# Attention scores on one head's 64 rows instead of two heads' 128, in a fused attention and FFN kernel

**Profiler page.** One profiled execution on the slowest core, in us unless ns is written; L12 is line 12 of the kernel. 1 busy time (PEld: TensorE's weight loads), 2 busy tenths in 40 slices (PEclk: granted clock), 3 DMA queues, 4 the chain that ended last, 5 costly groups with the idle time before them and its releaser, 6 DMA issues.

```text
span 149.4 us, 2666 instructions; the slowest of 8 cores (145.6 to 149.4 us)
## 1 busy us (share of the span) xinstructions
PE 127.4 (85%) x1004; PEld 68.9 (46%) x1004; DVE 89.6 (60%) x155; ACT 82.0 (55%) x148; POOL 80.7 (54%) x67
## 2 busy tenths in 40 slices
PE   7379679696988997999790699999989969999992
PEld 2034132233622232125220335866668437999881
DVE  0255868967898779669899939531333930354211
ACT  0301588899899599859764268867132320433300
POOL 8183590509609999200089996299995720005600
PEclk9999978999999999999999569999999999999999
DMA  4899999532256835199870000000000000001011
GB/s 97 183 347 286 312 318 339 226 108 75 88 108 184 320 117 171 41 267 304 235 318 0 0 4 2 0 4 0 0 0 4 0 0 4 0 4 70 2 40 35
DMA packets 6861, 17.24 MB, mean 115 GB/s; under 512 B 960, under 2 KB 2496, under 8 KB 6848
## 3 DMA queue, kind: packets, MB, share of 16 engines
q10 hardware_dynamic: 3024, 9.71, 20.6%
q1 hardware_dynamic: 3824, 7.36, 15.5%
HBM read 16.00 MB, written 1.05 MB: 114 GB/s over the span
## 4 chain that ended last, share of the span: by engine, by line
PE 58%; DVE 20%; DMA 9%; ACT 6%; issue 3%; POOL 1%; SPq 1%; POOLq 1%
PE ff_ps L290 17%; PE pv_ps L398 10%; DVE maxima L650 7%; PE mx_ps L379 5%; DMA cin<-in_ctxt 5%; PE st_ps L363 5%; DMA q_st<-max_row 4%; PE mx_ps L306 3%; DVE cin L698 3%; PE st_ps L306 2%; DVE cin L696 2%; ACT w_up L579 2%; ACT k_st L518 2%; DVE cin L693 2%; PE ff_ps L379 2%
## 5 line engine op out<-in xcount | busy, mean ns | idle before, releaser
L650 DVE TENSOR_REDUCE maxima<-mx_ps 128x1 f32<-128x512 f32 x43 | 28.9, 685 | 10.9 <-PE mx_ps L379 10.8
L536 ACT ACTIVATE probs<-st_ps 128x512 f32<-128x512 f32 x43 | 25.0, 606 | 7.8 <-PE st_ps L363 7.6
L379 PE MATMUL mx_ps<-k_st,q_st 128*128 128x512 f16 x60 | 20.5, 392 | 5.9 <-DVE maxima L650 5.0
L772 POOL TENSOR_TENSOR stage_b<-split,stage_b 128x512 f16<-128x512 f32 x8 | 9.7, 1215 | 17.2 <-ACT stage_b L493 17.0
L290 PEld LDWEIGHTS ff_ps<-xT,w_up 128*128 128x128 f16 x256 | 15.5, 99 | 5.6 <-issue 4.2
L398 PE MATMUL pv_ps<-probs,v_sb 128*32 128x512 f32 x128 | 17.9, 633 | 0.0
L363 PE MATMUL st_ps<-q_st,k_st 128*128 128x512 f16 x43 | 16.8, 391 | 1.0 <-DMA q_st<-max_row 0.5
L290 PE MATMUL ff_ps<-xT,w_up 128*128 128x128 f16 x256 | 17.2, 222 | 0.0
L290 PEld LDWEIGHTS ff_ps<-xT,w_gate 128*128 128x128 f16 x256 | 14.7, 98 | 2.4 <-issue 1.4
L290 PE MATMUL ff_ps<-xT,w_gate 128*128 128x128 f16 x256 | 15.5, 219 | 0.0
L618 DVE SCALAR_TENSOR_TENSOR hu<-split,ff_ps 128x512 f32<-128x512 f32 x8 | 5.5, 686 | 16.1 <-ACT split L499 16.1
(11 more groups left out here) (137 smaller groups left out, 227.4 us busy)
## 6 DMA issues: line engine op xcount, KB each, us to landing
stage_a<-in_wup ACTq DMA_DIRECT2D x8, 512.0 KB, 13.7
stage_b<-in_wgate ACTq DMA_DIRECT2D x8, 512.0 KB, 3.6
stage_a<-in_wdown SPq DMA_DIRECT2D x8, 512.0 KB, 6.5
xin<-in_x SPq DMA_DIRECT2D x2, 256.0 KB, 6.9
w_gate<-in_rotary ACTq DMA_DIRECT2D x2, 256.0 KB, 8.9
w_gate<-in_select SPq DMA_DIRECT2D x1, 512.0 KB, 10.4
k_st<-k_scr SPq DMA_DIRECT2D x6, 64.0 KB, 2.3
q_st<-q_scr SPq DMA_DIRECT2D x6, 64.0 KB, 2.4
```

Source lines behind the costliest of these rows:

```text
L379: mm = MM(mx_bank(m)[:, :], q_st[b][:, a, P * j:P * j + P], k_st[b][:, 2 * a + hh, :], start=True, stop=True)
L536: A(probs[:, prob_slot(s), :], st_bank(s)[:, :], ACT.Exp, scale=1.0 / (SHIFT * float(HD) ** 0.5)).then_inc(exp_done, 1)
L650: V.reduce_max(maxima[:, col:col + 1], mx_bank(m)[:, :], axis=AX.X).then_inc(mx_done, 1)
L772: G.tensor_tensor(hid[n // 4][:, tiles, 1, :], hb[:, n % 2, :].rearrange("p (e r) -> p e r", e=4), hid[n // 4][:, tiles, 0, :], ALU.subtra ...
```

**Old kernel.**

| what | value |
|---|---|
| time, median of 3 runs | 151.92 us (151.16 to 153.04) |
| the profiled execution | 151.25 us, span of its slowest core 149.4 us |
| PE, DVE, ACT, POOL busy | 127.4, 89.6, 82.0, 80.7 us |
| chain that ended last | PE 58%, DVE 20%, DMA 9%, ACT 6% |

**Computes.**

```python
# x, ctx: (16, 128 channels, 512 tokens); 8 heads of 16 channels
q = rotary(split_heads(Wq @ layernorm(x) + bq))
k = rotary(split_heads(Wk @ ctx + bk))
v = split_heads(Wv @ ctx + bv)
p = softmax(q @ k.T / sqrt(16))                 # 512 x 512 for each head
x = x + tanh(g_xattn) * (Wo @ merge_heads(p @ v) + bo)
# FFN on rows of 512, weights rounded to -1, 0, 1 times mean(|w|)
h = silu(layernorm(x) @ ternary(W_up).T) * (layernorm(x) @ ternary(W_gate).T)
out = x + tanh(g_ffn) * (h @ ternary(W_down).T)
```

**Modification.** Score and maxima matmuls take the 64 rows of one head, in k_st as in q_st, and k_st is laid out by pairs of heads, without zero rows. So one ScalarE move fills a pair of heads where two did, and fewer rows are set by GpSimd. The maxima are turned into rows in fp32 by a matmul with the identity, and the scaling by 1/SHIFT, an instruction of its own before, moves into the copy out of PSUM. A small VectorE addition makes the one bias column. The slot tables stay.

```diff
-        q_st, k_st = both("q_st", [P, PAIRS, SEQ], f16), both("k_st", [P, HEADS, SEQ], f16)
+        q_st, k_st = both("q_st", [P, PAIRS, SEQ], f16), both("k_st", [P, PAIRS, SEQ], f16)
...
-                    MM(st_bank(s)[:, :], k_st[b][:, 2 * a + hh, P * j:P * j + P], q_st[b][:, a, :],
+                    rows = slice(64 * hh, 64 * hh + 64)
+                    MM(st_bank(s)[:, :], k_st[b][rows, a, P * j:P * j + P], q_st[b][rows, a, :],
...
-                        mm = MM(mx_bank(m)[:, :], q_st[b][:, a, P * j:P * j + P], k_st[b][:, 2 * a + hh, :],
+                        mm = MM(mx_bank(m)[:, :], q_st[b][rows, a, P * j:P * j + P], k_st[b][rows, a, :],
...
-                    pe.wait_ge(max16_done, p + 1)
-                    TR(misc16[0:8, 0:P], max16[:, 8 * p:8 * p + 8], ident16[:, :]).then_inc(misc_ready, 1)
+                    pe.wait_ge(mx_done, 8 * p + 8)
+                    MM(misc[0:8, 0:P], maxima[:, 8 * p:8 * p + 8], ident, start=True, stop=True).then_inc(misc_ready, 1)
...
-                for hh in range(2):
-                    A(k_st[0][:, 2 * a + hh, :], ps[0][:, :], ACT.Identity, bias=krow_sb[hh],
-                      scale=half_sb[hh]).then_inc(sel_moved, 1)
+                if a == 0:
+                    act.wait_ge(krow_set, 1)
+                A(k_st[0][:, a, :], ps[0][:, :], ACT.Identity, bias=krow_sb[:, :]).then_inc(sel_moved, 1)
...
+            dve.wait_ge(first_loaded, 16)
+            V.tensor_tensor(krow_sb[:, :], krow_parts[0], krow_parts[1], ALU.add).then_inc(krow_set, 1)
...
-                    if m % 8 == 7:
-                        p = m // 8
-                        dve.wait_ge(mx_done, m + 1)
-                        V.tensor_scalar(max16[:, 8 * p:8 * p + 8], maxima[:, 8 * p:8 * p + 8], 1.0 / SHIFT, None,
-                                        ALU.mult).then_inc(max16_done, 1)
...
-                    V.tensor_copy(max_row[p % 2][:, :], misc16[0:8, 0:P]).then_inc(misc_done, 1)
+                    V.tensor_scalar(max_row[p % 2][:, :], misc[0:8, 0:P], 1.0 / SHIFT, None, ALU.mult).then_inc(misc_done, 1)
...
-            set_rows([(k_st, (64, P), 0, 2, 0.0), (k_st, (0, 64), 1, 2, 0.0), (k_st, (32, 64), 0, 2, TWO_MINUS_SHIFT)])
+            set_rows([(k_st, (32, 64), TWO_MINUS_SHIFT), (k_st, (96, P), TWO_MINUS_SHIFT)])
...
-            set_rows([(k_st, (96, P), 1, 2, TWO_MINUS_SHIFT), (q_st, (32, 64), 0, 1, 0.0), (q_st, (96, P), 0, 1, 0.0)])
+            set_rows([(q_st, (32, 64), 0.0), (q_st, (96, P), 0.0)])
```

More of the change, by code:

```diff
@@ L44 @@
 FIRST_SLOT = -LEAD
-LAST_SLOT = SLOTS + 10
+LAST_SLOT = SLOTS + 12
 FFN_SLOT = SLOTS - LEAD
@@ L147, in flamingo_block @@
         th, hb = (split[:, 1024 * i:1024 * (i + 1)].rearrange("p (n t) -> p n t", n=2) for i in range(2))
-        q_st, k_st = both("q_st", [P, PAIRS, SEQ], f16), both("k_st", [P, HEADS, SEQ], f16)
+        q_st, k_st = both("q_st", [P, PAIRS, SEQ], f16), both("k_st", [P, PAIRS, SEQ], f16)
         abs_up = [w_up[:, 1024 * c:1024 * (c + 1)] for c in range(8)]
         abs_gate = [hu[:, 512 * (c % 4):512 * (c % 4 + 1)].bitcast(f16) for c in range(8)]
-        abs_down = [k_st[0][:, 2 * c:2 * c + 2, :].rearrange("p a t -> p (a t)") for c in range(4)]
+        abs_down = [t[:, 2 * c:2 * c + 2, :].rearrange("p a t -> p (a t)") for t in (k_st[0], q_st[0]) for c in range(2)]
         probs = sb("probs", [P, RING, SEQ])
@@ L162, in flamingo_block @@
         bk_sb, bkr_sb, bq_sb, bqr_sb, bo_sb = (one[:, c:c + 1] for c in (C_BK, C_BKR, C_BQ, C_BQR, C_BO))
-        half_sb, krow_sb = ([one[:, c + hh:c + hh + 1] for hh in range(2)] for c in (C_HALF, C_KROW))
+        krow_parts, krow_sb = [one[:, C_KROW + hh:C_KROW + hh + 1] for hh in range(2)], sb("krow", [P, 1])
         wv_sb, wo_sb, bv_sb, ident = (two[:, c:c + CH] for c in (C_WV, C_WO, C_BV, C_ID))
@@ L166, in flamingo_block @@
         ones, warm = sb("ones", [P, P]), nc.const_aps.tensor(1.0, (P, 1), mybir.dt.bfloat16)
-        maxima, max16 = sb("maxima", [P, SLOTS]), sb("max16", [P, SLOTS], f16)
+        maxima = sb("maxima", [P, SLOTS])
         max_row = [sb(f"max_row{i}", [8, P], f16) for i in range(2)]
@@ L207, in flamingo_block @@
         st_loaded = sem("st_loaded")
-        mx_ready, mx_done, max16_done, row_done = (sem(n) for n in ("mx_ready", "mx_done", "max16_done", "row_done"))
+        mx_ready, mx_done, krow_set = (sem(n) for n in ("mx_ready", "mx_done", "krow_set"))
         row_loaded = [sem(f"row_loaded{i}") for i in range(2)]
@@ L340, in select_pair @@
                     else:
-                        pe.wait_ge(sel_moved, (2, 4)[a - 2])
+                        pe.wait_ge(sel_moved, (1, 2)[a - 2])
                     pe.wait_ge((k_high, q_high)[is_q], 1)
@@ L357, in _ @@
                     if s == 0:
-                        pe.wait_ge(sel_moved, 11)
+                        pe.wait_ge(sel_moved, 7)
                     if s == FIRST_IN_MX:
@@ L371, in _ @@
                         pe.wait_ge(sel_q0_moved, 1)
-                    if b == 0 and m % 8 < 2:
-                        pe.wait_ge(sel_moved, 3 * a + 2 if a else m + 1)
+                    if b == 0 and m % 8 == 0:
+                        pe.wait_ge(sel_moved, 2 * a + 1)
                     if m == TILES:
@@ L417, in _ @@
                     pe.wait_ge(xn_done, b + 1)
-                    pe.wait_ge(sel_moved, 10)
+                    pe.wait_ge(sel_moved, 6)
                     MM(pv_ps[:, :], wq_sb, xn[b][:, :], start=True, stop=True).then_inc(q_ready, 1)
@@ L434, in _ @@
                     if p == 0:
-                        pe.wait_ge(ident_done, 1)
-                        pe.wait_ge(sel_moved, 5)
-                    pe.wait_ge(max16_done, p + 1)
-                    TR(misc16[0:8, 0:P], max16[:, 8 * p:8 * p + 8], ident16[:, :]).then_inc(misc_ready, 1)
+                        pe.wait_ge(second_loaded, 16)
+                        pe.wait_ge(sel_moved, 3)
+                    pe.wait_ge(mx_done, 8 * p + 8)
+                    MM(misc[0:8, 0:P], maxima[:, 8 * p:8 * p + 8], ident, start=True, stop=True).then_inc(misc_ready, 1)
                 if s in OT:
@@ L460, in _ @@
                     take_misc(("xT", b))
+                    if b == 0:
+                        pe.wait_ge(ident_done, 1)
                     pe.wait_ge(x_split, 2 * (b + 1))
@@ L784, in set_rows @@
             def set_rows(rows):
-                for t, r, h0, step_h, value in rows:
-                    words = t[1][:, :, :].bitcast(f32)[r[0]:r[1], h0::step_h, :]
+                for t, r, value in rows:
+                    words = t[1][:, :, :].bitcast(f32)[r[0]:r[1], :, :]
                     G.memset(words, value).then_inc(rows_set, 1)
@@ L860, in through_scratch @@
                         r = 64 * hh + HD * i
-                        heads = slice(hh, None, 2) if st is k_st else slice(None)
-                        sp.dma_start(st[1][r:r + HD, heads, :],
+                        sp.dma_start(st[1][r:r + HD, :, :],
                                      scr[l, :, :].rearrange("(a hh c) t -> hh c a t", hh=2, c=HD)[hh]).then_inc(st_loaded, 16)
             load_row(0)
-            sp.wait_ge(rows_set, 6)
+            sp.wait_ge(rows_set, 4)
             through_scratch(k_hl, k_st, k_scr, k_high, k_low, k_written, (0, 0, 1))
```

**Outcome.** New time over old: 1.033, so slower.

The changed kernel takes 157.2 us (median of 4 runs), against 152.24 us for the kernel before on the same chip: a ratio of 1.033, 95% interval 1.024 to 1.042, so slower. The profiled execution took 157.34 us, with a span of 155.5 us on its slowest core. Runs in which the cores of one die ran at a lower clock are left out of the ratios.

The account below looks back on a forecast made before the run. The prediction took ScalarE to bound the kernel where the change acts first, and TensorE alone the FFN tail. Gains of 1.8 (moves), 0.8 (maxima scaling) and 0.8 (overlap) summed to 3.4 us, giving 148.5 us, range 144.5 to 153.5.

Parts of the forecast that it names:

- the FFN from about 90 us on: FFN tail, from about 90 us: TensorE alone and unchanged by the change, so no term in the sum.
- the lower clock: Attention stage: TensorE granted its lower clock, eight P·V groups and score matmuls cost some 9 us, about 157 us; slower chance 0.18.
- the moves into k_st: Before the first exponential: three dropped ScalarE moves on the path, 0.72 us each, 2.2 us, counted as 1.8 us gain.
- the scaling of the maxima: Rows of maxima: fp16 scaling goes, replaced by scaling in an existing copy out of PSUM; 0.8 us gain over eight rows.
- matmuls on different halves: Neighbouring slots: one slot's maxima matmul can overlap the next's score matmul; gain capped by busy ScalarE at 0.8 us.

**Why the prediction was wrong.**

The prediction was 148.5 us, in a range of 144.5 to 153.5; the kernel took 157.2 us, 3.3% longer than before. The main cause of the loss is that the score and maxima matmuls take 64 rows: with nothing but the 128 rows put back (each score tile then sums two heads), the changed kernel took 151.0 us, 0.988 of the kernel before. The 6.2 us between 151.0 and 157.2 have two parts: a price for each switch between 64-row and 128-row matmuls, and more time at the lower of TensorE's two clock levels (1.2 GHz in place of 2.4). How the loss divides between them is not firm.

- **Missed: the change of form between matmuls, from 64 rows to 128 and back.** The prediction put this at nothing: it said that the FFN from about 90 us on was TensorE alone and unchanged. It looked at the end, which is indeed the same (33.3 us from the first down tile, before and after), and passed over slots 50 to 63, where one score tile stands among FFN tiles of 128 rows. There a 64-row matmul does not share its time with the next weight load, as a 128-row one did: 0.88 us from one score tile to the next instead of 0.66. Fourteen tiles at 0.2 us are 2.8 us; the stretch from the first FFN tile to the first down tile grew by 2.6 us on average, from 28.7 to 31.4. With 64 rows in these slots alone the kernel took 152.9 us, 1.9 more than with 128 everywhere (3.0 by the shortest run of each), and the stretch 30.9 us. TensorE is the bound in this stretch (busy for 28.3 of 29 us from 84 us on, before), so the loss goes straight to the end. The kernel before had shown a like gap: where its P·V strips follow a 128-row matmul, their weight load starts 0.31 us after that matmul and not together with it.
- **Named but put down as unlikely: the lower clock.** The prediction had this as its strongest way to the other side, with 157 us, and gave slower by over 2% a chance of 0.18. Time at the lower clock rose from 10.7 to 23.5 us per core. But it did not come where the prediction put it, in eight P·V groups of the attention stage: of a core's 16 or so groups one to three took 1.4 to 1.9 us, where before it was one, and the others about 1.06 us as before. It came up to the first exponentials (two fp32 projections of q took 2.9 us together on the slowest core, and 2.0 us on a core that kept the upper clock; the whole stage took 13.1 to 13.9 us on the three cores that kept the upper clock and 15.8 to 17.4 us on the four that lost it most) and around the layer norm at 70 to 93 us. So the 157 us of that rival is met partly by luck: it left out the first part of the loss. It also falls unevenly: cores ran the same program in 146.3 us (clock 0.942) and 155.5 us (clock 0.890), and the slowest counts. With 64 rows up to slot 49 alone the kernel took 154.9 us in the median, 3.9 more than with 128 everywhere, with 17.9 us per core at the lower clock against 9.0; by the shortest run of each it is 2.7 more, and the runs spread from 151.9 to 156.3 us with the clock of the slowest core. How much of this is the clock and how much is changes of form in the early slots was not separated.
- **Near in size, but not by the mechanism given: the moves into k_st.** Forecast 1.8 us, as nearly the whole of three moves on the path. On the new layout with 128 rows the first exponential came 13.3 us after the first maxima tile, against 15.0 before: 1.7 us, of which the maxima part alone gives 0.2. But some of this is the clock: on cores that kept the upper clock in this stage it is about 1.2 us (14.4 against 13.1). On the path one move of 0.76 us is gone; of what the earlier moves gave back, ScalarE spends 1.0 us in a longer wait for TensorE's selection (1.32 us against 0.34). The moves were not tried alone. In the kernel as changed the lower clock took the gain back (15.2 us).
- **Mis-sized: the scaling of the maxima.** Forecast 0.8 us, read off its longest case, 0.95 us; the median of the eight is 0.20. This part alone gave 151.2 us, a ratio of 0.997 (0.993 to 1.001), so about 0.5 us, and perhaps nothing.
- **Right in its kind, outweighed: matmuls on different halves.** They do run together, two score tiles starting 0.01 us apart. The Trainium skill, TensorE: Matmul & The Clock Gate, section The mechanism, says the same of tiles in different row groups, with starts some 4 ns apart. From the first exponential to the second layer norm the kernel with 64 rows up to slot 49 took 40.6 us, against 41.4 and 41.8 in two kernels with 128 rows there: 0.8 to 1.2 us, where 0.8 was forecast. In the kernel as changed this stage took 42.1 us (41.9 before), so that the gain is not seen there. The changes of form and the clock cost more than that.

What stays open is why the lower clock is granted more often with 64 rows. That overlapping matmuls leave TensorE less to do is not the whole of it: with all of them on the same half, so that none overlap, four cores kept the upper clock but for 6.8 to 10.2 us and four were at the lower one for 23.9 to 30.7 us, one of them for 16 us on end with TensorE busy for 15.16. Forty-two added matmuls raised the clock (lower-clock time 16.2 us) and made the kernel no faster, 158.1 us: up to the first exponential it took 17.9 us in place of 15.2, which fits 14 of them at 0.2 us each.

**What to carry to other kernels.**

A matmul on part of the array's rows can pay only where its neighbours are of the same form (here at most 1.2 us, in one stage); before cutting rows, read which matmuls stand next to it, and count 0.15 to 0.2 us for each lone tile between matmuls of another form (2.2 to 2.6 us for fourteen here), in every stretch where TensorE is the bound. When a change cuts the rows of TensorE's matmuls, look at the granted clock of every core, since the slowest of eight cores sets the time and the clock makes them differ. And size a term by the median of its group, not by the one long case that a timeline shows.

**What was not expected of the hardware.**

- A 128-row weight load starts with the 128-row matmul before it (93.72 us for both), but after a 64-row matmul it comes 0.32 us later (97.85 and 98.17). Between 64-row matmuls on the same half there is no such cost: with all score and maxima matmuls on one half they followed each other at 0.21 to 0.22 us (42.16, 42.37 and 42.59 us).
- At the lower clock, a TensorE busy for 15.16 of 16 us with a mixture of 64-row and 128-row matmuls kept the lower clock throughout on one core (granted clock 0.50), while another core with the same program kept the upper one with 14.11 us (1.00).
